# Cross-attention: values per tile with columns of ones, scaling after the values, group ends moved later

## The edit

The values of a tile are now computed tile by tile, one tile late, with the turned probabilities as weights and the values as moving operand. Each head has 17 columns, 16 of values and one of ones, so that the 17th holds the sum of the exponentials. VectorE inverts these sums and scales the 256 outputs of the tile (`scale2`). TensorE turns the scaled output in two transposes, which follow the third turn of the probabilities two tiles later. The sums and divisions over 16 x 77 are gone from VectorE and GpSimd. The low halves of the rows (`low_x2`) move from VectorE to GpSimd. Projection, residual, norm, logits and top two of a group, and the placing of the first half, stand later in the order.

```diff
-PAIR_CHUNKS = [(2 * j * SC // P, ((2 * j + 2) * SC - 1) // P) for j in range(HALF // 2)]
+V_HEADS = [(c * P // SC, (c * P + VROWS[c] - 1) // SC + 1) for c in range(VC)]
+OW = HD + 1
...
-        vbd = sb("vbd", [P, B, 2, VC, P])
+        vbd = sb("vbd", [P, B, 2, VC, HALF * OW])
+        vone = sb("vone", [P, VC, HALF])
...
-        X2_BANK = (6, 6, 0)
+        X2_BANK = (6, 6, 2)
+        O2 = bank[5][:, 0:2 * HALF * OW]
...
             def turn_probs(n, between):
-                if n < NT - 2:
-                    pe.wait_ge(p2_done, n + 1)
-                else:
-                    pe.wait_ge(last_divided, n - NT + 3)
+                pe.wait_ge(p2_exp, n + 1)
                 for j, chunks in enumerate(TURNS):
-                    m = 3 * n + j
-                    if m >= 2:
-                        pe.wait_ge(pT_done, m - 1)
+                    if j == 0 and n:
+                        pe.wait_ge(pT_done, 3 * n)
+                        pe.wait_ge(o2T_done, max(n - 2, 0))
+                    elif j == 1 and n:
+                        pe.wait_ge(o2_scaled, n - 1)
+                        pe.wait_ge(logits_taken, max(0, min((n - 5) // 4, 2)))
+                    elif j == 2:
+                        pe.wait_ge(pT_done, 3 * n + 1)
+                        if n >= 2:
+                            turn_o2(n - 2, 2 * P)
...
-            def values2(g, half, queries=slice(0, 4 * P)):
...
-                for k in range(2):
-                    for j, chunks in enumerate(PAIR_CHUNKS):
-                        c, out_rows = chunks[k], slice(2 * HD * j, 2 * HD * j + 2 * HD)
-                        mm = pe.matmul(bank[6 + half][out_rows, queries], vbd[0:VROWS[c], g // 2, half, c, out_rows], pT[0:VROWS[c], half, c, queries],
-                                       start=(k == 0), stop=(k == 1), skip_group_check=True)
+            def values2(n):
+                b = n // 4 // 2
+                pe.wait_ge(pT_done, min(3 * n + 5, 3 * NT))
+                if n:
+                    pe.wait_ge(o2_scaled, n)
+                for half in range(2):
+                    for c in range(VC):
+                        lo, hi = (0, HALF) if c == 0 else V_HEADS[c]
+                        mm = pe.matmul(O2[:, (half * HALF + lo) * OW:(half * HALF + hi) * OW], pT[0:VROWS[c], half, c, n % PT * P:n % PT * P + P],
+                                       vbd[0:VROWS[c], b, half, c, lo * OW:hi * OW], start=(c == 0), stop=(c == VC - 1), skip_group_check=True)
+                mm.then_inc(o2_ready, 1)
+
+            def turn_o2(n, at):
+                pe.wait_ge(o2_scaled, n + 1)
+                for half in range(2):
+                    tr = pe.transpose(bank[4][:, at + half * P:at + half * P + P], o2n[:, n % ON, half * P:half * P + P], ident[:, :])
+                tr.then_inc(o2_turned, 1)
...
                 if i == 1 and g < TG - 1:
                     turn_probs(n, lambda k: [project_q2(g + 1, half) for half in range(2)] if k == 0 else None)
+                    values2(n - 1)
...
+                    turn_probs(n, next_scores)
+                    if i == 0 and g > 1:
+                        pe.wait_ge(pT_done, 3 * n + 2)
+                        logits2(g - 2)
+                    if n:
+                        values2(n - 1)
...
+                if i == 1 and g:
+                    project_o2(g - 1)
+                if n == NT - 3:
+                    rank(0)
+                    rank(1)
+                if i == 3 and g:
+                    turn_x2(g - 1)
...
-            def sum_probs(n):
-                dve.wait_ge(p2_exp, n + 1)
-                dve.tensor_reduce(sum2[:, n % SR, :], sc2[:, n % SR, :, :], AX_X, ALU.add).then_inc(s2_summed, 1)
-                dve.wait_ge(s2_summed, n + 1)
-                dve.reciprocal(inv2[:, n % SR, :], sum2[:, n % SR, :]).then_inc(s2_recip, 1)
+            def scale2(n):
+                out = O2.rearrange("p (a h d) -> p a h d", a=2, d=OW)
+                inv = inv2[:, n % 2, :].rearrange("p (a h) -> p a h", a=2)
+                dve.wait_ge(o2_ready, n + 1)
+                dve.reciprocal(inv, out[:, :, :, HD]).then_inc(o2_recip, 1)
+                dve.wait_ge(o2_recip, n + 1)
+                if n >= ON:
+                    dve.wait_ge(o2_turned, n - ON + 1)
+                dve.tensor_tensor(o2n[:, n % ON, :].rearrange("p (a h d) -> p a h d", a=2, d=HD), out[:, :, :, 0:HD],
+                                  inv.rearrange("p a (h o) -> p a h o", o=1).to_broadcast([P, 2, HALF, HD]), ALU.mult).then_inc(o2_scaled, 1)
...
-                if n == NT - 5:
+                if n == NT - 3:
                     place(0)
...
-            def divide(n):
-                pool.wait_ge(s2_recip, n + 1)
-                sc = sc2[:, n % SR, :, :]
-                pool.tensor_tensor(sc, sc, over_heads(inv2[:, n % SR, :]), ALU.mult).then_inc(p2_done, 1)
+            def low_x2(g):
+                for n in range(4 * g, 4 * g + 4):
+                    pool.wait_ge(xrow_done, n + 1)
+                    pool.tensor_tensor(xrow[:, n, D:2 * D], xres[:, n, :], xrow[:, n, 0:D], ALU.subtract).then_inc(xlow_done, 1)
...
+                if i == 0 and g > 1:
+                    low_x2(g - 2)
+                if n == NT - 3:
+                    for k in range(2):
+                        for j in range(2):
+                            scatter(k, j)
             for k in range(2, HT):
                 for j in range(2):
                     scatter(k, j)
+            low_x2(TG - 2)
```

More of the change, by code:

```diff
@@ L34 @@
 SR = 4
+PT = 3
+ON = 3
 FAR = 3
@@ L60 @@
 EC = 17
-MASK_STEPS = 9
+MASK_STEPS = 10
 SOON = 14
-LATE = 6
+LATE = 7
 LOADS = len(Q_BLOCKS) + len(K_BLOCKS)
@@ L205, in build @@
         max2 = sb2("max2", [P, SR, H])
-        sum2 = sb2("sum2", [P, SR, H])
-        inv2 = sb2("inv2", [P, SR, H])
-        pT = sb2("pT", [P, 2, VC, 512])
+        inv2 = sb2("inv2", [P, 2, H])
+        pT = sb2("pT", [P, 2, VC, PT * P])
         o2T = sb2("o2T", [P, 2, 512])
+        o2n = sb2("o2n", [P, ON, D])
         logits = sb2("logits", [P, NT, NE])
@@ L279, in build @@
         START2 = (2, 3, 5)
-        LOGITS = [bank[i][:, c:c + 4 * NE] for i, c in ((6, 0), (6, 0), (2, 0), (3, 0))]
+        LOGITS = [bank[i][:, c:c + 4 * NE] for i, c in ((5, FREE), (5, FREE), (2, 0), (3, 0))]
         RANKS = [bank[3][:, c:c + (HT + 1) * NE].rearrange("p (n e) -> p n e", e=NE) for c in (FREE, 128)]
         Y_BANK = (6, 7)
-        SCORED = (9, 13)
-        X2_BANK = (6, 6, 0)
+        X2_BANK = (6, 6, 2)
+        O2 = bank[5][:, 0:2 * HALF * OW]
         BLOCKS = 2 * HB
@@ L332, in load_late @@
                 late = [(w_in[n][:, :, :], t[n].rearrange("(c p) n -> p c n", p=P)) for n in ("cwq", "cwo")]
-                late += [(before[:, :], t["before"]), (b1[:, :, :], t["b1"].rearrange("e (c p) -> p e c", p=P)),
+                late += [(vone[:, :, :], t["vone"].rearrange("p (c h) -> p c h", c=VC)), (before[:, :], t["before"]), (b1[:, :, :], t["b1"].rearrange("e (c p) -> p e c", p=P)),
                          (maski, t["mask"].rearrange("(n p) s -> p n s", p=P)),
@@ L585, in turn_x1 @@
                 elif g > 1:
-                    pe.wait_ge(y2_done, g * 4 - 4)
+                    pe.wait_ge(y2_done, g * 4 - 8)
+                    pe.wait_ge(x2T_done, 2 * g - 4)
                 for c in range(C2):
@@ new lines, in turn_o2 @@
+            def turn_o2(n, at):
[3 more added lines that the diff above has]
+                tr.then_inc(o2_turned, 1)
+            def project_o2(g):
+                pe.wait_ge(o2T_done, g * 4 + 4)
+                pe.wait_ge(q2_done, min(2 * g + 6, 2 * TG))
+                if g:
+                    pe.wait_ge(y2_done, 4 * g)
+                    pe.wait_ge(x2T_done, min(2 * g, 2 * TG - 4))
@@ L666, in turn_x2 @@
                     pe.wait_ge(s2_taken, NT)
+                    pe.wait_ge(ranks_taken, 1)
                 for c in range(C2):
@@ L704, in rank @@
                     pe.wait_ge(constants_done, 2)
+                    pe.wait_ge(s2_taken, NT)
                 for i in range(4):
@@ L806, in _ @@
                     turn_probs(n, lambda k: [project_q2(g + 1, half) for half in range(2)] if k == 0 else None)
+                    values2(n - 1)
                     for half in range(2):
                         next_scores(half)
-                elif i == 3 and g < TG - 1:
-                    turn_probs(n, lambda k: None)
                 else:
                     turn_probs(n, next_scores)
+                    if i == 0 and g > 1:
[3 more added lines that the diff above has]
+                        values2(n - 1)
                 if i == 0 and g < TG - 1:
                     turn_x1(g + 1)
-                if i == 1 and 0 < g < TG - 1:
-                    turn_x2(g - 1)
-                if i == 3 and g < TG - 1:
-                    values2(g, 0)
-                    if n == NT - 5:
[L820 to L833, removed]
+                if i == 1 and g:
```

(98 more changed lines are left out.)

44 lines of the change are left out of this document (8 added, 36 removed).

## The computation

```python
x = _layernorm(x + attn(x))
# cross-attention, 16 heads of 16 columns, 77 keys
energy = einsum('bhqd,bhkd->bhqk', Q, K) * scale
energy = where(mask == 0, -1e9, energy)
attn = softmax(energy, axis=-1)
out = einsum('bhqk,bhkd->bhqd', attn, V)
x = _layernorm(x + out.reshape(B, S, 256) @ Wo + bo)
# experts: top 2 of 8 by x @ Wg + bg, weights by softmax of the two logits
y = x + sum_of_two_experts(x)
x = _layernorm(gamma * layernorm(y) + beta)
```

## Where the time went without the edit

| What | Value |
|---|---|
| Time, median of 3 runs (lowest to highest) | 847.38 us (842.76 to 849.05) |
| The profiled execution: its own time / its span | 845.14 us / 843.3 us |
| Granted TensorE clock, mean | 0.924 |
| Busy over the span | PE 84%, DVE 76%, ACT 58%, POOL 36% |
| Chain that ended last, by engine | PE 52%, DVE 24%, DMA 7%, issue 6%, POOL 4%, ACT 4% |
| Start of two takes of scores, four tiles apart (chain) | 522.38 and 559.70 us |
| 480 to 600 us, busy in six windows of 20 us | DVE 17.7 to 19.8 each, PE 13.2 to 16.4 each |

### Its profile

The page is one execution under the profiler, slowest core; times in us unless marked ns, Lnnn a source line. Parts: engine busy times, 40 slices in busy tenths (PEclk is TensorE's granted clock), DMA queues, the critical chain, the costliest instruction groups (busy, mean ns, idle before and its releaser), DMA issues.

```text
span 843.3 us, 14848 instructions
## 1 busy us (share of the span) xinstructions
PE 706.5 (84%) x4730; PEld 332.2 (39%) x4760; DVE 637.2 (76%) x1087; ACT 487.6 (58%) x982; POOL 305.1 (36%) x249
## 2 busy tenths in 40 slices
PE   6789999999999999999998778867678898788800
PEld 3442222223232222222222245544457776566600
DVE  3497888877888787788875689999917655589765
ACT  2215777767776777677777653543336665457621
POOL 8000600000000198893002465657722574444411
PEclk9898999999999999999999978898669999899965
DMA  6746031030410589886000081000141332412121
GB/s 198 189 114 145 22 76 38 14 81 20 82 33 20 121 241 269 262 257 183 2 1 2 0 330 70 1 2 1 60 143 49 97 126 87 141 54 91 59 100 50
DMA packets 51172, 80.75 MB, mean 96 GB/s; under 512 B 16469, under 2 KB 35416, under 8 KB 49690
## 3 DMA queue, kind: packets, MB, share of 16 engines
q1 hardware_dynamic: 37065, 44.91, 19.6%
q0 software_dynamic: 9952, 31.29, 11.9%
q10 hardware_dynamic: 4080, 3.61, 1.6%
HBM read 48.21 MB, written 33.11 MB: 96 GB/s over the span
## 4 chain that ended last, share of the span: by engine, by line
PE 52%; DVE 24%; DMA 7%; issue 6%; POOL 4%; ACT 4%; SPq 1%; DVEq 1%; ACTq 0%; POOLq 0%
PE bank L544 12%; PE bank L536 11%; PE quad L517 11%; PE quad L868 5%; DVE rowmax L959 5%; PE bank L885 4%; DMA kstack<-k_parts 3%; PE bank L468 3%; DVE hl L1189 2%; DVE sc L1062 2%; ACT probs L1495 2%; POOL x_sorted L1785 2%; DVE max L1069 2%; DVE sum L1074 1%; DMA qstack<-q_parts 1%
## 5 line engine op out<-in xcount | busy, mean ns | idle before, releaser
L959 DVE TENSOR_REDUCE rowmax<-quad 128x1 f32<-128x1024 f32 x256 | 302.9, 1218 | 76.2 <-PE quad L517 75.6
L1495 ACT ACTIVATE probs<-bank 128x512 f32<-128x512 f32 x512 | 284.1, 595 | 111.5 <-PE bank L536 108.6
L536 PE MATMUL bank<-qstack,kstack 98*128 98x512 bf16 x512 | 194.4, 387 | 13.6 <-ACT probs L1495 11.0
L517 PE MATMUL quad<-kstack,qstack 96*128 96x512 bf16 x512 | 177.5, 387 | 13.3 <-DMA qstack<-q_parts 6.0
L868 PE MATMUL quad<-xbT,w 128*128 128x128 bf16 x1104 | 120.5, 224 | 26.3 <-DVE hl L1189 16.4
L544 PE MATMUL bank<-probs,v_all 128*32 128x512 f32 x1024 | 139.0, 611 | 0.0
L536 PEld LDWEIGHTS bank<-qstack,kstack 98*128 98x128 bf16 x512 | 49.0, 97 | 194.4 <-ACT probs L1495 163.6
L868 PEld LDWEIGHTS quad<-xbT,w 128*128 x1104 | 91.3, 100 | 54.2 <-issue 38.8
L1619 ACT ACTIVATE hid<-quad,b 128x128 f32<-128x128 f32 x184 | 52.5, 369 | 59.7 <-PE quad L868 58.8
L517 PEld LDWEIGHTS quad<-kstack,qstack 96*128 96x128 bf16 x512 | 48.6, 99 | 74.2 <-DVE rowmax L959 36.5
L1839 POOL DMA_INDIRECT y_tokens<-ysb,dest x46 | 47.3, 1029 | 82.7 <-DVE ysb L1203 74.9
(11 more groups left out here) (184 smaller groups left out, 948.3 us busy)
## 6 DMA issues: line engine op xcount, KB each, us to landing
xb<-x_sorted SPq DMA_DIRECT2D x46, 129.0 KB, 2.1
x_sorted<-blank POOLq DMA_DIRECT2D x6, 774.0 KB, 8.6
w1raw<-in_w POOLq DMA_DIRECT2D x8, 512.0 KB, 6.1
w2raw<-in_w POOLq DMA_DIRECT2D x8, 512.0 KB, 6.6
w_split<-w1two POOLq DMA_DIRECT2D x8, 512.0 KB, 5.7
w_split<-w2two POOLq DMA_DIRECT2D x8, 512.0 KB, 4.0
w<-w_split SPq DMA_DIRECT2D x16, 256.0 KB, 5.7
w<-w_split SPq DMA_DIRECT2D x4, 1024.0 KB, 11.7
```

The costliest lines, as they stand in the source:

```text
L517: mm = pe.matmul(bank[2 * (p % 2) + e], q, kstack[slot][0:MAXROW, j, e * 512:e * 512 + 512], start=True, stop=True)
L536: mm = pe.matmul(bank[4 + i % 2], kstack[slot][0:KROWS, j, kt * P:kt * P + P], qstack[slot][0:KROWS, half, j, :], start=True, stop=True)
L959: dve.tensor_reduce(rowmax[:, k % 2, p:p + 1], quad[:, 2 * (p % 2):2 * (p % 2) + 2, :].rearrange("p a n -> p (a n)"), AX_X, ALU.max).then_ ...
L1495: act.activation(probs[:, i % PR, :], bank[4 + i % 2], ACT.Exp, scale=INV4).then_inc(probs_ready, 1)
```

## On the chip

Change in run time: +2.7%.

| | before | after |
|---|---|---|
| Time, median | 845.4 us (10 runs) | 868.96 us (9 runs, 865.7 to 873.02) |
| Ratio to before, 95% interval | | 1.0273 (1.0248 to 1.0298) |
| Span of the profiled execution | 843.3 us | 865.8 us |
| Busy in the span: PE, DVE, POOL | 706.5, 637.2, 305.1 us | 730.6, 601.6, 282.7 us |
| First scatter of the first half | 592.25 us | 619.83 us |

The change makes the kernel 2.7% slower. The last two lines of the table place all of it: the expert stage starts 22.9 us later and then lasts as long as before. The mean granted clock of TensorE is 0.922 over this execution, against 0.924 before, so a lower clock over the whole isn't the cause.

The account below looks back on a forecast made before the run. VectorE was taken to bound the cross-attention stage before, TensorE after the change. The terms, -5 us for shorter groups, +6 for later placing, -1 for a lighter expert start, sum to about zero: 847 us, range 835 to 861.

Parts of the forecast that it names:

- VectorE bounds the cross-attention stage before, and is relieved: Cross-attention stage: VectorE busy 19.76 of 20 us; its share of a 37.3 us group falls by 8 us to some 28.
- The price of the values on TensorE: Cross-attention values: ten narrow fp32 matmuls a tile, 0.35 us each, 12 us a group against 3.9 us in the old form.
- the bound passes to TensorE and a group shrinks by 2 us, 5 us over the stage: Cross-attention: TensorE, at 37 or perhaps 35 us a group, becomes the bound; about 2 us less per group, 5 us overall.
- the later placing costs 6 us: Before the first expert block: placing the first half moves from tile 11 to tile 13, putting its 16 scatters 6 us later.
- GpSimd's freedom from the divisions gives time back at the scatters: First-half scatters: GpSimd's divisions are gone, counted within the 6 us delay of placing, with no separate size given.
- VectorE's lighter start of the expert stage gives 1 to 2 us: Start of the expert stage: VectorE has less to do there, which gives back 1 to 2 us.
- The slow side: Cross-attention: clock doesn't rise, narrow matmuls cost 0.35 us, scatters start 12 us late, 860 us; slower by over 1%: 0.30.

## Looking back

### Why the prediction was wrong

The forecast was 847 us and no change; the time is 869 us, and the kernel is 2.7% slower. The main cause is that the scatters of the first half of the tokens, behind which the expert stage starts, begin 27.6 us later (619.8 against 592.3 us). Two causes of it were isolated. The ranking now stands behind two more tiles in TensorE's order: put late in the kernel before, with nothing else changed, it costs 1.06%, about 9 us. And the value matmuls on TensorE are dearer: with the values and turned probabilities in bf16, which make them cheap and leave the order, the changed kernel comes from 1.0273 to 1.0067 of the time before, about 17 us. The two overlap and aren't terms of a sum: the bf16 values took 37 us of busy time off TensorE for these 17.

Point by point:

- That VectorE bounds the cross-attention stage before, and is relieved: right. It was forecast to lose 8 us of a group's 37.3; it loses 9.9 (35.0 to 25.2 us busy).
- The price of the values on TensorE: forecast 12 us a group against 3.9, by the gate matmuls at 2.81 us for 16 records. Measured, the 20 records of a tile take 2.34 to 2.44 us at the full clock and 4.53 us at half of it, and the stage's value matmuls are busy 45.9 us against 20.6. That is 25 us more, where the forecast meant 32, 8 a group. The price was too high: the granted clock around the gate matmuls it was read from was 0.64 (533 to 537 us), and at the full clock 16 such records take 1.95 us in the changed kernel. A group of the changed kernel keeps TensorE busy for 31.3 us, not 37. The Trainium skill, "TensorE: Matmul & The Clock Gate", section "LDWEIGHTS (loading the stationary operand)", gives a weight load a time in nanoseconds of its columns over 1.2; an estimate by it, 20 x 107 ns, is 2.1 us a tile. The trace is near it at the full clock, 2.34 us, and not at half of it, where the measured 4.53 us decides. Records that stream 136, 51 and 34 columns take 117 ns on average and those of the gate, which stream 8, take 122; weight loads are busy for 2.22 of 2.25 us of a tile's values, so these rows agree that the loads set the pace.
- That the bound passes to TensorE and a group shrinks by 2 us, 5 us over the stage: this step failed. It took the longer of the two engines' sums as the group's time. From the take of tile 0's scores to that of tile 12 the kernel before took 104.8 us and the changed one 105.6: nothing was gained. A group of the changed kernel (tiles 9 to 13) lasts 39.7 us with TensorE busy for 31.3 and VectorE for 25.2: neither is full, the group alternates between them. TensorE ran its matmuls in program order, and the turn of the normed rows, placed at the end of each group, held it for 7.1 and 6.0 us while VectorE did take, scaling and norm; the kernel before had no such wait. With the norm put ahead of the take on VectorE, nothing taken away, these waits fell to 3.1 us each and the kernel from 1.027 to 1.017. With the values in bf16 and the order kept the same twelve tiles took 95.9 us, so the gain was there to be had, and the fp32 price of the values used it up.
- That the later placing costs 6 us: mis-sized, and the term that counts most. From the take of tile 12 to the first expert block the changed kernel needs 73.0 us where the kernel before needs 52.9, 20.1 us more. The late order alone, in the old kernel, makes 8.9 us of that. The forecast gave the 6 us without a sum, and left out what stands between the top two and the ranking on TensorE in the changed kernel: the values of tile 12 (4.53 us) and a projection (5.69 us), at a granted clock of 0.66 in that stretch.
- That GpSimd's freedom from the divisions gives time back at the scatters: not shown. The 16 scatters take 20.8 us from first to last instead of 25.1, but 19.2 us in the old kernel with late placing, which keeps all its divisions. It is the late place that puts them close together. They also hold a root that waits for group 2; with the ranking moved up by 6.7 us GpSimd stood 6.4 us at that root, and the time hardly moved (1.022). With the root moved back too it came to 1.019, about 7 us better than the change.
- That VectorE's lighter start of the expert stage gives 1 to 2 us: not seen. That part lasts 220.6 us against 221.0, within what it varies from kernel to kernel (219.7 to 222.2).
- The slow side (narrow matmuls at their full price because the clock doesn't rise, scatters 12 us late, 860 us) named dear narrow matmuls and late scatters, and both came. They came without its condition: the group's clock was 0.91 against 0.87 before, and a tile's values cost less than it assumed. The delay was more than twice as large.

What stays open: the kernel whose values are cheap and whose ranking stands early was tried only in part, since the output of a group is turned two tiles late and a true early ranking would need another pipeline; and the cheap values and the earlier norm weren't tried together. How much of the relief of VectorE could be had at all is therefore not shown. No variant was faster than the kernel before; the best two, both with bf16 values, had medians of 853.99 and 854.31 us against 847.62.

### What to carry to other kernels

When a bound engine is relieved, don't take the longer of the two engines' sums as the new period: look for each place where an in-order engine waits for the other within a group, and add it. Find the one event that starts the next stage (here the first scatter), and list in order what every engine has to finish before it; here two tiles of delay cost about 9 us in the old kernel, before any work had become dearer. Swapping the operands of a matmul, so that the large operand is loaded as weights and few columns stream, has a price of its own: TensorE was busy 45.9 us here where the old form took 20.6, and bf16 values brought 17 us of the time back.

### What the runs showed of the hardware

- The norm of four tiles on VectorE took 3.30 us in the kernel before and 1.38 us in the changed one, the same four instructions of the same shape; over the stage their mean fell from 726 to 410 ns. In the slow case GpSimd ran a subtraction of 2.34 us over the same stretch, in the fast one it stood idle from 550.8 to 562.4 us. That the two share something is what this suggests; no run isolates it.
- Ten bf16 value matmuls of a tile took 0.48 us, 48 ns each, against 117 ns for one record in fp32, of which each matmul has two, so 2.34 us became 0.48. The Trainium skill, "TensorE: Matmul & The Clock Gate", section "Weight-path perf modes — Fast Weight Load (FWL) and DoubleRow", says that a faster weight load is used for 128 weights that aren't fp32 and measures it at about twice. The trace is of that order, with median weight loads of 98 ns against 192 and 48 against 117 ns a record; the streamed values are bf16 too, so no run isolates the load.
- The same projection (16 records) took 5.69 us in the changed kernel and 3.70 us with the ranking ahead, both after an idle time of about 6 us and a turn at the same place in the order: the granted clock over the projection was 0.63 in the one and 1.00 in the other. A term of 2 us on the path can hang on where the clock's low stretch falls.
